# Attention: block-diagonal queries written by DMA for the transposed scores, and value products two units at a time

## What was changed

The keys-on-partitions scores are now one matmul of 512 columns per unit: the weights are the plain transposed keys (KT), and the moving operand is a block-diagonal copy of the queries (QD). QD is zeroed once, and for each sequence four DMAs from SBUF to SBUF put the queries of each of the four row blocks in place. ScalarE makes KT by one more copy per sequence. KD now serves only the first scores and has two buffers where it had four; so have QD, ON and OT. The value products of two units are issued together, after the second of them is ready. The integer feed-forward weights now lie in the space of HT, and the context loads are issued between the query DMAs.

```diff
-        KD = sb("KD", [128, GROUP, TILES, 4, S], F32R)
+        KT = sb("KT", [128, GROUP, TILES, S], F32R)
+        QD, KD = (sb(n, [128, 2, TILES, 4, S], F32R) for n in ("QD", "KD"))
...
+            def spread_q(L, n):
+
+                sp.wait_ge(L.q_sb, n + 1)
+                if n >= 2:
+                    sp.wait_ge(L.st_ps, TILES * (n - 1))
+                elif L is L1:
+                    sp.wait_ge(L0.st_ps, TILES * B)
+                for j in range(4):
+                    r = slice(32 * j, 32 * j + 32)
+                    sp.dma_start(QD[r, n % 2, :, j, :].bitcast(F32), QT[r, n % GROUP].bitcast(F32)).then_inc(L.qd_in[n % 2], 16)
+
+            sp.wait_ge(zeros, 2)
+            for L in (L0, L1):
+                next_ctx(L, 1)
+                for n in range(B):
+                    if n % GROUP == GROUP - 1:
+                        next_ctx(L, n // GROUP + 2)
+                    spread_q(L, n)
...
-                        for j in range(4):
-                            i = nc.tensor.matmul(dst[:, j * S:(j + 1) * S], KD[:, s, t, j, :], QT[:, s, t, :],
-                                                 start=False, stop=True, skip_group_check=True)
-                        i.then_inc(L.st_ps, 1)
-
-                def step_pv(g, n):
-                    s, t = divmod(n, TILES)
-                    pe.wait_ge(L.exp_done, UNITS * g + n + 1)
-                    if t == 0:
+                        nc.tensor.matmul(dst[:], KT[:, s, t, :], QD[:, s % 2, t].rearrange("p j q -> p (j q)"),
+                                         start=False, stop=True, skip_group_check=True).then_inc(L.st_ps, 1)
+
+                def step_pv(g, last):
+
+                    if last % 2 == 0:
+                        return
+                    s = last // TILES
+                    if last % TILES == 1:
                         pe.wait_ge(L.v_moved, GROUP * g + s + 1)
                         wait(pe, L.o_sb, GROUP * g + s)
-                    for j in range(4):
-                        i = nc.tensor.matmul(bank[O_BANK][32 * j:32 * j + 32, t * S:(t + 1) * S], V[:, s, 4 * t + j, :],
-                                             P[:, n % PRING, j * S:(j + 1) * S], start=True, stop=True,
-                                             tile_position=(0, 32 * j))
-                    i.then_inc(L.pv_done, 1)
+                    pe.wait_ge(L.exp_done, UNITS * g + last + 1)
+                    for n in (last - 1, last):
+                        t = n % TILES
+                        for j in range(4):
+                            i = nc.tensor.matmul(bank[O_BANK][32 * j:32 * j + 32, t * S:(t + 1) * S], V[:, s, 4 * t + j, :],
+                                                 P[:, n % PRING, j * S:(j + 1) * S], start=True, stop=True,
+                                                 tile_position=(0, 32 * j))
+                        i.then_inc(L.pv_done, 1)
...
+                        wait(act, L.s_ps, UNITS * g + TILES * (s - 1))
                         wait(act, L.st_ps, UNITS * (g - 1) + TILES * (s + 1))
                         nc.scalar.copy(*k_block(s, 0))
                         nc.scalar.copy(*k_block(s, 1))
 
                     def move2(s):
                         nc.scalar.copy(*k_block(s, 2))
-                        nc.scalar.copy(*k_block(s, 3)).then_inc(L.k_sb, 1)
+                        nc.scalar.copy(*k_block(s, 3))
+                        nc.scalar.copy(KT[:, s].rearrange("p t k -> p (t k)"), bank[SIDE[1]][:]).then_inc(L.k_sb, 1)
```

More of the change, by code:

```diff
@@ L91, in build @@
         hmean = sb("hmean", [128, 2 * H])
-        w_int = sb("w_int", [128, 3, FF], I32)
         wgu = sb("wgu", [128, 2, FF])
@@ L123, in build @@
         osum = sb("osum", [128, GROUP, H])
-        ON = sb("ON", [128, GROUP, C])
-        OT = sb("OT", [128, GROUP, S])
+        ON = sb("ON", [128, 2, C])
+        OT = sb("OT", [128, 2, S])
         wide = sb("wide", [128, 3, GROUP * 2 * C])
@@ L136, in build @@
         HT = sb("HT", [128, FCH, T])
+        w_int = HT[:, :, 0:FF].bitcast(I32)
         rn = sb("rn", [128, GROUP])
@@ L217, in __init__ @@
                 self.k_sb = sem(f"{layer}_k_sb")
+                self.qd_in = [sem(f"{layer}_qd{n}_in") for n in range(2)]
                 self.s_ps = sem(f"{layer}_s_ps")
@@ L331, in _, with next_ctx @@
                 sp.dma_start(dst[:], a[n]).then_inc(wm_in, 16)
[L332 to L339, removed]
+            def next_ctx(L, g):
+                if g < GROUPS:
+                    sp.wait_ge(L.proj_ps, GROUP * g)
+                    load_ctx(L, g)
+                elif L is L0 and g == GROUPS:
+                    sp.wait_ge(L0.proj_ps, B)
+                    load_ctx(L1, 0)
+            def spread_q(L, n):
[14 more added lines that the diff above has]
+                    spread_q(L, n)
             with sp.Fori(0, GROUPS) as g:
@@ L352, in k_block @@
             r = slice(32 * j, 32 * j + 32)
-            return KD[r, s, :, j, :], bank[SIDE[1]][r, :].rearrange("p (t k) -> p t k", t=TILES)
+            return KD[r, s % 2, :, j, :], bank[SIDE[1]][r, :].rearrange("p (t k) -> p t k", t=TILES)
         def twice(src):
@@ L576, in _ @@
             token_rstd(L0, 0)
-            nc.gpsimd.memset(KD[:, 2:4].rearrange("p s t j k -> p (s t j k)").bitcast(F32), 0.0).then_inc(zeros, 1)
+            nc.gpsimd.memset(QD[:].rearrange("p s t j k -> p (s t j k)").bitcast(F32), 0.0).then_inc(zeros, 1)
             attention(L0, 0)
@@ L685, in step_scores @@
                         wait(pe, L.max_done, UNITS * g + n - len(S_BANK) + 1)
-                        nc.tensor.matmul(bank[S_BANK[n % 2]][:], QT[:, s, t, :], KD[:, s, t].rearrange("p j k -> p (j k)"),
+                        nc.tensor.matmul(bank[S_BANK[n % 2]][:], QT[:, s, t, :], KD[:, s % 2, t].rearrange("p j k -> p (j k)"),
                                          start=True, stop=True).then_inc(L.s_ps, 1)
@@ L694, in step_scores @@
                             pe.wait_ge(L.mt_sb, GROUP * g + s + 1)
+                            pe.wait_ge(L.qd_in[s % 2], 64 * (GROUP // 2 * g + s // 2 + 1))
                         for j in range(4):
@@ L723, in step_on @@
                     pe.wait_ge(L.on_ready, GROUP * g + s + 1)
-                    nc.tensor.transpose(bank[M_BANK][:, M_ONT], ON[:, s, :], ident[:]).then_inc(L.ont_ps, 1)
+                    nc.tensor.transpose(bank[M_BANK][:, M_ONT], ON[:, s % 2, :], ident[:]).then_inc(L.ont_ps, 1)
                 def step_out(g, s):
                     pe.wait_ge(L.ot_sb, GROUP * g + s + 1)
-                    nc.tensor.matmul(bank[M_BANK][:, M_OUT], OT[:, s, :], wo[layer][:], start=True, stop=True)\
+                    nc.tensor.matmul(bank[M_BANK][:, M_OUT], OT[:, s % 2, :], wo[layer][:], start=True, stop=True)\
                         .then_inc(L.out_ps, 1)
@@ L980, in step_on @@
                     act.wait_ge(L.ont_ps, GROUP * g + s + 1)
-                    nc.scalar.copy(OT[:, s, :], bank[M_BANK][:, M_ONT]).then_inc(L.ot_sb, 1)
+                    nc.scalar.copy(OT[:, s % 2, :], bank[M_BANK][:, M_ONT]).then_inc(L.ot_sb, 1)
                 def group(g, extra):
@@ L1277, in step_o @@
                     dve.wait_ge(L.recip_done, GROUP * g + s + 1)
-                    V_.tensor_tensor(ON[:, s, :].rearrange("p (h d) -> p h d", d=D), o[:, :, 0:D],
+                    V_.tensor_tensor(ON[:, s % 2, :].rearrange("p (h d) -> p h d", d=D), o[:, :, 0:D],
                                      osum[:, s, :].unsqueeze(2).broadcast_to([128, H, D]), ALU.mult)\
@@ L1297, in attention @@
                 group(GROUPS - 1, more)
-            V_.memset(KD[:, 0:2].rearrange("p s t j k -> p (s t j k)").bitcast(F32), 0.0).then_inc(zeros, 1)
+            V_.memset(KD[:].rearrange("p s t j k -> p (s t j k)").bitcast(F32), 0.0).then_inc(zeros, 1)
             token_stats(L0, 0)
```

## The program it belongs to

```python
# layer 0, cross attention
q = (query @ Wq.T).reshape(B, T, H, D).transpose(0, 2, 1, 3)
k = (key @ Wk.T).reshape(B, T, H, D).transpose(0, 2, 1, 3)
v = (value @ Wv.T).reshape(B, T, H, D).transpose(0, 2, 1, 3)
att = jnp.einsum('bhqd,bhkd->bhqk', q, k) * scale
att = jax.nn.softmax(att, axis=-1)
y = jnp.einsum('bhqk,bhkd->bhqd', att, v)
y = y.transpose(0, 2, 1, 3).reshape(B, T, C)
return y @ Wo.T
...
x = x + _L0_xattn_ref(_layernorm(x, axis=-1), ctx_1024, ctx_1024, L0_xattn_Wq, ...)
x = x + _L0_ffn_ref(_layernorm(x, axis=-1), ...)      # gated, hidden width 384
x = x + _L1_xattn_ref(_layernorm(x, axis=-1), ctx_1024, ...)
x = x + _L1_ffn_ref(_layernorm(x, axis=-1), ...)      # 16 experts and a causal attention
```

## Where the time went without the edit

| what | value |
|---|---|
| time, median of 3 runs | 581.12 us (579.42 to 581.48) |
| the profiled execution | 581.42 us, its span 579.6 us |
| TensorE busy | 477.7 us (82% of the span) |
| VectorE busy | 424.9 us (73%) |
| ScalarE busy | 298.9 us (52%) |
| GpSimd busy | 144.6 us (25%) |
| the chain that ended last | TensorE 42%, VectorE 31%, issue 15%, ScalarE 6% |
| granted TensorE clock, mean | 0.906 of full speed |
| a context load by DMA, 256 KB | 3.1 us from issue to landing |

### One profiled run, no edit

One profiled execution on the slowest core, in us unless ns is written; L12 is line 12 of the kernel. 1 busy time (PEld: TensorE's weight loads), 2 busy tenths in 40 slices (PEclk: granted clock), 3 DMA queues, 4 the chain that ended last, 5 costly groups with the idle time before them and its releaser, 6 DMA issues.

```text
span 579.6 us, 10979 instructions
## 1 busy us (share of the span) xinstructions
PE 477.7 (82%) x3850; PEld 385.9 (67%) x3850; DVE 424.9 (73%) x1150; ACT 298.9 (52%) x693; POOL 144.6 (25%) x135
## 2 busy tenths in 40 slices
PE   1699989899598886695996996899678988999687
PEld 1377767667476765474774775777577777887676
DVE  7486765666965888878778778787488898884644
ACT  1566866767642223654654664675445726538230
POOL 5100100000620031233033033010262633634500
PEclk9889999999787978597897897899888999999898
DMA  6400000000000000000000000000000000000000
GB/s 197 165 2 20 1 17 4 2 18 0 1 1 2 1 14 6 0 2 19 1 2 19 3 0 0 0 1 1 2 1 0 1 2 18 2 2 17 1 17 21
DMA packets 6090, 8.41 MB, mean 15 GB/s; under 512 B 2081, under 2 KB 3745, under 8 KB 5921
## 3 DMA queue, kind: packets, MB, share of 16 engines
q1 hardware_dynamic: 6048, 7.87, 4.1%
HBM read 6.82 MB, written 1.05 MB: 14 GB/s over the span
## 4 chain that ended last, share of the span: by engine, by line
PE 42%; DVE 31%; issue 15%; ACT 6%; POOL 4%; DVEq 0%; POOLq 0%; ACTq 0%
PE bank L699 5%; PE bank L671 4%; PE bank L710 4%; PE bank L867 4%; PE bank L686 3%; DVE negm L1260 3%; DVE XH L1143 3%; PE bank L696 3%; PE bank L719 2%; DVE TH L1556 2%; DVE QK L1154 2%; PE bank L811 2%; PE bank L813 2%; PE bank L812 2%; DVE wide L1440 2%
## 5 line engine op out<-in xcount | busy, mean ns | idle before, releaser
L1260 DVE TENSOR_REDUCE negm<-bank 128x4 bf16<-128x512 f32 x128 | 87.3, 687 | 26.9 <-PE bank L686 25.6
L970 ACT ACTIVATE P<-bank 128x512 f32<-128x512 f32 x128 | 76.6, 598 | 57.9 <-PE bank L699 54.9
L699 PE MATMUL bank<-QT,KD 128*128 128x128 f32 x512 | 85.8, 292 | 0.0
L686 PE MATMUL bank<-KD,QT 128*128 128x512 f32 x128 | 68.1, 538 | 18.4 <-DVE QT L1170 11.1
L699 PEld LDWEIGHTS bank<-QT,KD 128*128 128x128 f32 x512 | 71.0, 201 | 0.0
L710 PE MATMUL bank<-P,V 128*32 128x128 f32 x1024 | 56.1, 292 | 0.4
L696 PE MATMUL bank<-MT,sel 128*128 128x128 bf16 x512 | 52.5, 227 | 0.0
L671 PE MATMUL bank<-ident,QK 128*128 128x128 f32 x256 | 43.6, 327 | 10.3 <-issue 5.0
L811 PE MATMUL bank<-wqkv_hi,QK 128*128 128x384 f32 x128 | 48.8, 381 | 3.5 <-DVE wide L1438 3.1
L671 PEld LDWEIGHTS bank<-ident,QK 128*128 128x128 f32 x256 | 37.2, 172 | 13.9 <-DVE QK L1154 7.2
L812 PE MATMUL bank<-wqkv_lo,QK 128*128 128x384 f32 x128 | 45.5, 355 | 0.0
(11 more groups left out here) (196 smaller groups left out, 1034.4 us busy)
## 6 DMA issues: line engine op xcount, KB each, us to landing
CT<-ctx_dram SPq DMA_DIRECT2D x8, 256.0 KB, 3.1
wide<-wqkv_dram SPq DMA_DIRECT2D x1, 1536.0 KB, 6.6
X<-x_dram SPq DMA_DIRECT2D x4, 256.0 KB, 5.3
out_dram<-X SPq DMA_DIRECT2D x4, 256.0 KB, 2.0
wmo<-wmo_dram SPq DMA_DIRECT2D x1, 512.0 KB, 7.0
wkv<-wkv_dram SPq DMA_DIRECT2D x2, 128.0 KB, 3.2
w_int<-wg_dram SPq DMA_DIRECT2D x1, 192.0 KB, 5.4
w_int<-wu_dram SPq DMA_DIRECT2D x1, 192.0 KB, 5.1
```

Source lines behind the costliest of these rows:

```text
L686: nc.tensor.matmul(bank[S_BANK[n % 2]][:], QT[:, s, t, :], KD[:, s, t].rearrange("p j k -> p (j k)"), start=True, stop=True).then_inc(L.s_ ...
L699: i = nc.tensor.matmul(dst[:, j * S:(j + 1) * S], KD[:, s, t, j, :], QT[:, s, t, :], start=False, stop=True, skip_group_check=True)
L970: nc.scalar.activation(P[:, n % PRING, :], bank[ST_BANK[n % 2]][:], ACT.Exp, scale=SCORE_SCALE)\
L1260: V_.tensor_reduce(negm[:, s, 4 * t:4 * t + 4], bank[S_BANK[n % 2]][:].rearrange("p (j k) -> p j k", j=4), AX, ALU.max, negate=True).then_ ...
```

## Timing with the edit

Slower: a run takes 0.59% more time than it did.

The changed kernel takes 583.47 us (median of 20 runs) against 580.28 us for the kernel before in the same comparison: a ratio of 1.0059, with a 95% interval of 1.004 to 1.0078. It is 0.6% slower, where 569 us had been forecast. The profiled execution took 585.62 us, its span is 583.8 us.

The account below looks back on a forecast made before the run. It took TensorE as the fullest engine in both attention layers, with VectorE close behind in layer 1. From 581 us it took 12 for matmul and 1 for pairing, and added 1 for copies: about 569 us, range 561 to 578.

Parts of the forecast that it names:

- ScalarE absorbs the copies: Attention layers: ScalarE takes one more 128x512 copy per sequence, 18 us in all, costing about 1 us at each layer's first sequence.
- The way to slower that was named: Attention layers: five-copy burst or late DMA makes TensorE wait about 0.6 us at 32 sequences, 588 us; slower: chance 0.07.
- The matmul time saved: Both attention layers: one 512-column product, 0.43 us, replaces four taking 0.57 us; about 0.14 us per unit, 18 us over 128.
- saves no matmul: Value products of the attention layers: taking them in pairs removes no matmul time and gains 1 us at most.
- The 1 us granted for fewer changes between tile shapes: Value products of the attention layers: issuing them in pairs gains 1 us at most from fewer tile shape changes.
- 80% of it shows in layer 0: Attention layer 0: of 9 us of TensorE time removed, 80% shows in the kernel's time, 7 us.
- 55% of it shows in layer 1: Attention layer 1: of 9 us of TensorE time removed, 55% shows, 5 us, since VectorE's work per unit is untouched.
- The DMAs: Diagonal queries: four 64 KB DMAs per sequence stay off the path; buffer free some 9 us ahead, 256 KB landed in 3.1 us.
- The key copies with two buffers: Key copies into KD in the attention layers: with two buffers they wait only for scores already issued; no time charged.

## Looking back

### Why the prediction was wrong

**The main cause.** The change saves TensorE work and pays with one more 128x512 copy per sequence on ScalarE, and in layer 0 TensorE waits for ScalarE, which around the key copies works without a gap. Added alone to the kernel before, the copy made it 597.06 us from 580.07 us, 17.0 us more. Taken out of the changed kernel, with the plain keys gathered by DMA instead and everything still computed, it made it 574.09 us, a ratio of 0.9856 (0.9788 to 0.9924) to the kernel before; with the copy simply left out it was 574.75 us, 8.7 us below the change's 583.47 us. So the change is a gain of about 5 us without the copy (580.07 to 574.75) and a loss of 3 us with it. In the traces nearly all of the copy's cost is in layer 0, which ends at 184.0 us with it and at 174.8 us without: 9.2 us for 16 sequences, 0.57 us each, about the copy's whole length of 0.59 us.

**Which wait carries the cost.** It is not mainly the wait of the next scores for the copy. With the scores released ahead of the copy, and the copy kept, the kernel took 581.88 us, 1.6 us less, with overlapping intervals. TensorE's wait ahead of the scores fell from 10.9 to 7.4 us, as short as without the copy (7.6 us), but layer 0 took 147.7 us from its first exponential to its end, against 147.1 us in the change and 139.8 us without the copy. The copy into OS, which stands behind the key copy on ScalarE, then made TensorE wait 2.6 us. So the cost goes with the copy's place on ScalarE, whichever signal stands ahead of it. That the order of ScalarE weighs more than the PSUM bank that the copy holds is read from the waits, and no run separates the two. Nor is it the clock: from 60 to 160 us the mean granted clock was 0.95 of full speed in the change and 0.95 without the copy.

**"ScalarE absorbs the copies": wrong, and the step that turned the sign.** The prediction compared ScalarE's busy time, 36.16 of 50 us, with the 18 us to be added and charged about 1 us, where the copy costs 8.7 us. A busy share tells whether an engine has room somewhere, not whether it is free at the moment that counts. From the key transposes to the scores ScalarE works without a gap, one exponential between the copies, and the distance went from 4.31 to 5.03 us where the two traces can be laid side by side, while TensorE's idle time ahead of the scores went from 0.26 to 1.65 us. With the plain keys by DMA the two are 4.51 and 1.13 us. So 0.52 us of that idle time is the copy's, and most of the rest is saved matmul time that turned into waiting. The trace of before had shown the wait already, small: 4.4 us ahead of the scores in the stretch from 24 to 160 us, 7.6 us in the change without the copy and 10.9 us with it.

**The way to slower that was named: right in kind.** It had the burst of five copies ahead of an exponential, or a late DMA, make TensorE wait about 0.6 us at each of 32 sequences, and 588 us. The burst is what costs, 0.57 us per sequence in layer 0; no late DMA shows: the page has 0.0 us of idle time of TensorE ahead of the product that reads the diagonal queries. It didn't reach 588 us since in layer 1 it is mostly hidden: the layer is 228.9 us after layer 0 in the change (412.9 - 184.0) and 228.1 us without the copy (402.9 - 174.8), where this distance has the feed-forward layer in it (229.2 us in the kernel before).

**The matmul time saved: right in size.** The single product takes 0.41 us where 0.43 us was forecast and four took 0.57 us. That the pairing of the value products "saves no matmul" was wrong for the busy time, which fell from 56.1 to 42.6 us for them; with it TensorE's busy time fell by 31.8 us. But the pairing was worth nothing that can be measured: undone alone, the kernel took 584.54 us against 583.47 us, with overlapping intervals. The 1 us granted for fewer changes between tile shapes is a term that no run shows.

**"80% of it shows in layer 0": too high.** Without the copy, layer 0 ended 5.9 us earlier than in the kernel before (180.7 to 174.8), where 7 us had been put down, and this includes whatever the pairing gave. With one of the four products left out of the kernel before, and nothing else changed, TensorE had 7 us less to do in layer 0 (0.57 to 0.46 us in each of 64 units), and the layer ended 3.5 us earlier (177.2 us), half of it.

**"55% of it shows in layer 1": wrong, a term of 5 us.** Nothing shows beyond the noise of single executions. Its later groups take 44.2 us before, 44.4 and 44.3 us in the change without the copy, and 44.1 and 44.2 us in the kernel before with one product in four dropped, which removes 0.11 us per unit and nothing else; its first group went from 42.8 to 41.8 us. That kernel gained about 3 us in all (578.77 against 581.91 us; ratio 0.9964, 0.9928 to 1.0001), far from the 14 us removed. The timeline of one group of layer 1 in the changed kernel shows what holds it (start us, duration us, and in brackets the idle time before and what ended it):

```profile
355.77 0.33 PE L749 MATMUL bank<-ident,ON 128*128 128x128 f32 x1 [1.66 <-DVE ON L1305]
355.86 0.50 PE L707 MATMUL bank<-KD,QT 128*128 128x512 f32 x1
356.20 0.40 PE L718 MATMUL bank<-MT,sel 128*128 128x128 bf16 x4
356.40 0.47 PE L720 MATMUL bank<-QD,KT 128*128 128x512 f32 x1
...
357.24 0.46 POOL L585 TENSOR_TENSOR wide<-wide,knw 128x128 f32<-128x128 f32 x1 [4.21 <-DVE wide L1245]
...
359.06 0.71 ACT L942 CAST QK<-wide 128x256 fp32r<-128x256 f32 x2 [4.63 <-DVE wide L1264]
...
360.17 0.26 ACT L1008 COPY OT<-bank 128x128 f32<-128x128 f32 x1
...
360.47 0.80 PE L753 MATMUL bank<-wo,OT 128*128 128x128 f32 x2 [3.59 <-ACT OT L1008]
```

VectorE and GpSimd normalize and rotate the heads step by step. ScalarE waits 4.63 us for that (L942), and the small copy of OT stands behind this wait in ScalarE's order, so that TensorE idles 3.59 us for it. The kernel before has the same gap with 3.07 us:

```profile
356.82 0.58 PE L728 MATMUL bank<-wo,OT 128*128 128x128 f32 x1 [3.07 <-ACT OT L981]
```

A TensorE that is done sooner only waits longer here. A busy share of 87% (43.40 of 50 us) had hidden a latency of other engines. The terms together account for the miss of 14.5 us (583.5 against 569), as a rough estimate: 7.7 us more for the copy, 5 us for layer 1, 1 us for layer 0 and 1 us for the pairing.

The Trainium skill's page "Perfetto Trace Analysis", section "Identifying the Most-Contended Engine", says to optimize the engine with the highest occupancy first, but for TensorE it doesn't go by the time that matmuls are busy; it judges by the useful work done and by the busy share of the weight loads. The prediction went by matmul busy time. In layer 1 of the kernel before, the weight loads were busy 33.97 of 50 us, well under VectorE's 42.09 us, and this agrees with the traces here, where less matmul work moved nothing in that layer. The advice of its section "Optimization Strategy" (in "Identifying Performance Opportunities"), to look for the gaps on that engine and for the semaphore that ends each, is what leads to the copy: 0.26 us of waiting for the last key copy before, 1.65 us for the new one after.

**The DMAs: right.** They landed in 2.0 us (median) and stayed off the path; the kernel with twice as many of them took 574.09 us. The Trainium skill's page "DMA: Bandwidth & Descriptors", section "Anatomy of one DMA — SWDGE (gpsimd) path", gives a fixed part of about 2.0 us for a DMA issued by GpSimd. These were issued by SyncE, and their 2.0 us for 64 KB is of the same size.

**The key copies with two buffers: put at nothing, and never tested alone.** The first copy started 1.10 us after the transposes before (124.74 - 123.64) and 1.23 us after them in the change (128.31 - 127.08). What the halved buffers of KD, ON and OT cost stays open; it is part of the 5 us that the rest of the change is worth.

What stays open too is why the copy costs 17.0 us in the kernel before and only 8.7 us in the changed one. The traces say where, not why. In layer 0 it costs about the same in both, 8.6 us (180.7 to 189.3) and 9.2 us. But in the kernel before it also lengthens layer 1, whose groups go from 42.8, 44.2 and 44.2 us to 45.7, 45.0 and 46.5 us.

### What to carry to other kernels

Before work is moved to an engine with a low busy share, follow the waits of the busiest engine for the receiving one: where the receiving engine runs back to back through the stretch that sets the pace, an added instruction can cost its full length (here 0.57 of 0.59 us per sequence in layer 0), however idle the engine is elsewhere. To give the signal ahead of the added instruction helps little when the instructions behind it are waited for as well. A short wait of the busiest engine for a helper (here 0.26 us) is a warning that the helper is nearly the pace, and that time saved on the busy engine can turn into that wait. Where a copy of the data already lies in SBUF and there is time to spare, a DMA can carry such a copy without taking a place in any compute engine's order.

### What the runs showed of the hardware

- A copy from PSUM to SBUF on ScalarE of 512 elements per partition took 573 to 578 ns on 32 partitions and 586 ns on 128: the four block copies cost nearly four times one full copy of the same data.
- A DMA of 64 KB from SBUF to SBUF, in pieces of 512 bytes, landed in 2.0 us (2.0 to 2.9). With 256 of them, which then landed in 2.1 us (median) and went with 43 to 68 GB/s in the attention stretches, the kernel took 574.09 us, no longer than the 574.75 us of the one with 128 of them, in which the plain keys are left out.
- The granted TensorE clock is a matter of stretches. From 300 to 350 us the mean was 0.90 of full speed with TensorE busy 43.30 us, 0.86 with 39.42 us (the change) and 0.83 with 35.63 us (the change without the copy). From 350 to 400 us it was 0.90 in all three, with TensorE busy 43.40, 38.54 and 42.12 us. The trace records only the full clock, 2.4 GHz, and half of it, 1.2 GHz, so a mean is a mix of both. That idle time lets the clock fall to the lower of two levels is also what the Trainium skill's page "TensorE: Matmul & The Clock Gate" says in its section "What's actually happening"; the first of these stretches agrees, and the second doesn't show it. As layer 1 is not paced by TensorE, its groups stayed at 44 to 45 us all the same.
